# Patch convolution on 128 contraction rows with taps split over two column halves, images sent first, down projection and output by chunk, all engine orders rewritten

## The chip, the cores and the metric

The kernel runs on one core of a Trainium2 chip. The metric is the device time of one execution in microseconds, and of several executions the median. All times below are microseconds unless ns is written. The five engines are TensorE (PE, with weight loads shown apart as PEld), VectorE (DVE), ScalarE (ACT), GpSimd (POOL) and SyncE (SP, which issues most transfers).

## The reference

64 images of 96 x 96 are cut to patches of 64 x 25 with a step of 12 columns, six patches (tokens) an image; each is projected to 64 numbers, then comes GELU. Behind it stand one attention block over the six tokens of an image (with layer norms before and after) and a dense mixture of 16 experts, of which each token's two best get a weight. All in float32.

```python
def reference(x, ...):
    h = gelu(unfold(x) @ tok_weight + tok_bias)            # (64, 6, 64), 64x25 patches, step 12
    a = layernorm(layernorm(h), ln1_g, ln1_b)
    q, k, v = split(a @ qkv_w + qkv_b)
    p = softmax(q @ k.T + rel_bias) * scale
    h = h + layernorm((p @ v) @ proj_w + proj_b, ln2_g, ln2_b)
    z = layernorm(h)
    dispatch = top-2 softmax weights of (z @ gate_w + gate_b)
    hidden = silu(z @ w1[e]) * (z @ w2[e])                 # 16 experts, 64 -> 128
    return h + sum_e dispatch[e] * (hidden[e] @ w3[e])     # 128 -> 64
```

## The kernel before

The program is written for each engine by hand: `vit_tower` has one block per engine, and the engine runs its calls in the order in which they are written there. Semaphores are the only coupling. There are four image tiles of 16 images, so 96 tokens a tile, and two chunks (`c` = 0, 1) of two tiles, 192 tokens each. Nearly every helper takes a chunk, and the order of the calls says how the two chunks are interleaved.

Transfers (SP, L224 to L245): taps `tokw`, image tiles 0 and 1, `small` (all small weights in one tensor), image tiles 2 and 3, then, behind tile 3's landing, the expert weights `w12` and `w3`; at the end one transfer of the result.

Convolution. An image's columns lie split by parity: even columns on partitions 0 to 63, odd ones on 64 to 127 (64 image rows each). `pack_low` (VectorE, L471) and `pack_high` (ScalarE, L318) copy a tile to `packed`, so that for a residue `r` of 0 to 5 the same column of every block of six lies side by side; `pack_last` (L322) adds one column. Copies of the taps to `tokw2` (L316, L469) put taps `r` and `r + 6` of a parity side by side as 128 output columns. `conv` (TensorE, L746) issues for each residue two matmuls: the even parity on rows 0 to 63 to bank `ps_a`, the odd one on rows 64 to 127 to `ps_b`, 224 moving columns each (seven blocks by 32 images). The thirteenth tap is a matmul on 64 rows (L755). In the result the two tap halves lie on partitions 0 to 63 and 64 to 127, one block apart, and the parities in two banks, so that four sums are to be joined: `even_part` (ScalarE, L332: L334 with the bias, L336) copies both halves of `ps_a` to `pre`, `add_odd` (VectorE, L509: L511, L514) adds those of `ps_b`, and `to_tokens` (TensorE, L765) multiplies by a stacked identity `fold2`, which adds the halves and turns the result to token rows in `ps_c`. ScalarE's `gelu` writes `h0`.

Beside it, weight maps are prepared: `fold_maps` (L730) and `join_maps` (L738) on TensorE, `projection` (L484) and `copy_maps` (L502) on VectorE.

Attention. `stats_in`, `power` (GpSimd, L285) and `scale_in` make the normalised `y`; `y_to_T` turns it, `copy_yT` (L543) brings it to SBUF, `project` (L786) makes `Z` with the joined map `G`; then scores with a row mask, their maximum, its subtraction by matmul, the exponential, `attend` (L825), output statistics, `residual` (makes `u`), `u_to_T` (L834, two transposes), `copy_uT` (ScalarE, L382, two copies of 64 partitions), `rstd_rows` (L841), `scale_x` (makes `xT`).

Experts. `logits` (L892), `best_two`, `places`, `dispatch`, `dispatch_to_T` and `low_part` (L656) make the weights of the experts. For each unit `k` of 0 to 7 (chunk and a group of four experts): `up(0, k)` (L910) makes gates, ScalarE `silu(k)`; `spread(k)` (L941) lays the weights over the partitions in the one bank `ps_p`; VectorE `weigh(k)` (L661) multiplies them to `xT`; `up(1, k)` makes values; VectorE `hidden(k)` (L668) multiplies both. Three pairs of banks take the ups in turn, in the order of the list `UPS`; an up waits until its pair was read. `down(p)` (L924) multiplies two experts (column halves) by `w3` for all 384 tokens and adds to `ps_y`. Since both chunks of a group must be there, `down(0)` comes only behind unit 4. When all eight are done, ScalarE copies `ysum` in two halves, `fold2` matmuls (L1000) turn it, and VectorE adds the residual (L710).

`keep_clock` (L719) issues matmuls on a zeroed tile whose result nobody reads; 13 stand at the start, single ones in the attention. In a trace every float32 matmul is two records of MATMUL; a transpose is one.

## Time and profile before

| what | us |
|---|---|
| three runs | 57.42, 59.65, 60.04 |
| median | 59.65 |
| profiled execution, its own time | 57.91 |
| its span, first to last instruction | 56.1 |
| time around the span | 1.81 |

The profile is of one execution, which ran nearer to the shortest of the three. Busy shares are over the whole span. Matmuls are pipelined, so that the records of TensorE overlap each other; the distance of the starts of like records tells its pace. PEclk is the clock granted by the throttle.

### The profile page before, as it was taken

The numbers are of one execution on the slowest core, as the hardware profiler recorded it, in microseconds if no ns is written. First come the engines' busy times: TensorE is split into PE (matmuls) and PEld (weight loads), VectorE is DVE, ScalarE is ACT, GpSimd is POOL, SyncE is SP. The second block draws the span as 40 slices with busy tenths as digits, with TensorE's granted clock in tenths as the row PEclk, the third lists the DMA queues.
The fourth block names the chain that finished last, engine by engine and source line by source line (L and its number), as shares of the span: only waits on it lengthen the run. The fifth ranks groups of instructions, "written<-read, shape, count | busy, mean of one in ns | idle before, by whom it ended". The sixth has DMA issues, their size and how long they took to land.

```text
span 56.1 us, 1012 instructions
## 1 busy us (share of the span) xinstructions
PE 47.7 (85%) x356; PEld 32.1 (57%) x358; DVE 34.3 (61%) x121; ACT 22.8 (41%) x49; POOL 10.1 (18%) x29
## 2 busy tenths in 40 slices
PE   1999939994987799978999679999999999999620
PEld 0333148592743788766689347896878754544310
DVE  3404367859747776574258767999999998510040
ACT  4404468552125186066947796056355000000300
POOL 4980024000040022007305068000000000000000
PEclk9999999999999999999999999999999999999995
DMA  0789960599993000000000000000000000000003
GB/s 0 176 293 337 377 272 10 111 380 432 415 397 146 0 0 0 0 0 6 0 0 0 0 0 0 12 0 0 0 0 0 0 0 0 12 0 0 0 0 70
DMA packets 1700, 4.83 MB, mean 86 GB/s; under 512 B 544, under 2 KB 672, under 8 KB 1440
## 3 DMA queue, kind: packets, MB, share of 16 engines
q1 hardware_dynamic: 1696, 4.77, 23.7%
q8 instruction: 3, 0.05, 0.3%
q14 instruction: 1, 0.01, 0.1%
HBM read 4.67 MB, written 0.10 MB: 85 GB/s over the span
## 4 chain that ended last, share of the span: by engine, by line
PE 56%; DVE 15%; DMA 10%; ACT 9%; issue 4%; SPq 1%; DVEq 0%
PE ps_d L927 10%; DMA img<-in_img 10%; PE ps_a L759 7%; PE ps_a L919 6%; PE ps_b L919 4%; PE ps_c L919 3%; PE ps_p L947 3%; ACT sil L407 3%; ACT pre L334 2%; DVE xd L664 2%; DVE pre L514 2%; PE ps_a L755 2%; PE ps_b L789 2%; DVE u L579 2%; PE ps_c L1000 2%
## 5 line engine op out<-in xcount | busy, mean ns | idle before, releaser
L722 PE MATMUL ps_d<-warm 128*128 128x512 bf16 x20 | 8.2, 544 | 1.3 <-DVE warm L461 1.2
L759 PE MATMUL ps_a<-packed,tokw 64*128 64x224 f32 x24 | 5.7, 365 | 0.9 <-DVE packed L473 0.9
L759 PE MATMUL ps_b<-packed,tokw 64*128 64x224 f32 x24 | 5.9, 371 | 0.0
L927 PE MATMUL ps_d<-hid,w 128*64 128x384 f32 x32 | 5.8, 495 | 0.0
L288 POOL TENSOR_TENSOR rstd<-ve,half_neg 96x2 f32<-96x2 f32 x4 | 2.8, 702 | 15.8 <-DVE ve L529 10.9
L759 PEld LDWEIGHTS ps_a<-packed,tokw 64*128 64x128 f32 x24 | 4.1, 186 | 2.4 <-issue 2.4
L722 PEld LDWEIGHTS ps_d<-warm 128*128 128x128 bf16 x21 | 2.5, 125 | 4.3 <-issue 2.8
L664 DVE TENSOR_TENSOR xd<-ps_p,xT 128x384 f32<-128x384 f32 x8 | 4.4, 551 | 0.8 <-PE ps_p L947 0.7
L759 PEld LDWEIGHTS ps_b<-packed,tokw 64*128 64x128 f32 x24 | 4.1, 186 | 0.0
L439 ACT COPY ysum<-ps_d 128x192 f32<-128x192 f32 x2 | 0.5, 322 | 8.7 <-PE ps_d L927 8.7
L407 ACT ACTIVATE sil<-ps_a 128x768 f32<-128x768 f32 x4 | 3.2, 805 | 2.1 <-PE ps_a L919 2.1
L947 PE MATMUL ps_p<-dT,both 40*128 40x384 f32 x8 | 3.5, 438 | 0.6 <-DVE dT L658 0.3
L320 ACT COPY packed<-img 128x336 f32<-128x336 f32 x4 | 3.3, 828 | 1.8 <-DMA img<-in_img 1.8
L672 DVE TENSOR_TENSOR hid<-ps_c,sil 128x768 f32<-128x768 f32 x4 | 3.8, 952 | 0.2
L919 PE MATMUL ps_c<-xd,w 64*128 64x192 f32 x32 | 3.9, 335 | 0.0
L919 PE MATMUL ps_a<-xT,w 64*128 64x192 f32 x32 | 3.8, 335 | 0.0
L473 DVE COPY packed<-img 128x336 f32<-128x336 f32 x4 | 2.3, 587 | 2.3 <-DMA img<-in_img 2.3
L927 PEld LDWEIGHTS ps_d<-hid,w 128*64 128x64 f32 x32 | 2.1, 136 | 2.5 <-issue 2.5
L710 DVE TENSOR_TENSOR res<-ps_c,h 96x128 f32<-96x128 f32 x2 | 0.6, 286 | 4.1 <-PE ps_c L1000 4.1
L919 PE MATMUL ps_b<-xT,w 64*128 64x192 f32 x24 | 3.0, 336 | 0.0
L919 PEld LDWEIGHTS ps_a<-xT,w 64*128 64x128 f32 x32 | 2.9, 186 | 0.1
L407 ACT ACTIVATE sil<-ps_b 128x768 f32<-128x768 f32 x3 | 2.4, 802 | 1.2 <-PE ps_b L919 1.2
(162 smaller groups left out, 94.1 us busy)
## 6 DMA issues: line engine op xcount, KB each, us to landing
w<-in_ffn SPq DMA_DIRECT2D x2, 1024.0 KB, 6.0
img<-in_img SPq DMA_DIRECT2D x4, 344.0 KB, 5.7
w<-in_ffn SPq DMA_DIRECT2D x1, 512.0 KB, 7.9
tokw<-in_tokw SPq DMA_DIRECT2D x1, 416.0 KB, 3.7
small<-in_small SPq DMA_DIRECT2D x1, 213.0 KB, 5.6
out_dram<-res SPq DMA_DIRECT2D x1, 96.0 KB, 1.7
```

The source lines that it names most:

```text
L288: nc.gpsimd.tensor_tensor(rstd[:, k, t], ve[:, k, t], half_neg[0:TOK, t], ALU.pow).then_inc(rstd_ready, 1)
L320: nc.scalar.copy(packed_of(t, HSTEP // 2, HSTEP), columns_of(t, HSTEP // 2, HSTEP)).then_inc(high_packed, 1)
L334: nc.scalar.activation(in_tokens(pre[0:C, c, :]), blocks_of(ps_a[c])[0:C, 0:SEQ, :], ACT.Identity, bias=tokb[0:C, :]).then_inc(even_ready, 1)
L407: nc.scalar.activation(sil[:, k, :, :], ps_up[slot_of(0, k)][:, :, 0:2 * CTOK], ACT.Silu).then_inc(silu_done, 1)
L473: nc.vector.tensor_copy(packed_of(t, 0, HSTEP // 2), columns_of(t, 0, HSTEP // 2)).then_inc(low_packed, 1)
L664: nc.vector.tensor_tensor(xd[:, k, :].rearrange("p (q n) -> p q n", q=2), ps_p[:, 0:2 * CTOK].rearrange("p (q n) -> p q n", q=2), two, ALU ...
L672: nc.vector.tensor_tensor(hid[:, 2 * j:2 * j + 2, :, chunk_cols(c)].rearrange("p q h n -> p h q n"), ps_up[slot_of(1, k)][:, :, 0:2 * CTOK ...
L722: mm(free_bank[:, first:first + columns], warm[:, 0:128], warm[:, 0:columns], start=True, stop=True)
L759: last = mm(out_bank[:, 0:CIMG * BLOCKS], tokw2[rows, r, :, :].rearrange("p h d -> p (h d)"), packed[rows, c, r, 0:BLOCKS, :].rearrange("p ...
L919: last = mm(ps_up[slot_of(i, k)][:, h, q * CTOK:(q + 1) * CTOK], up_weights(i, h, 2 * j + q), xd[rows, k, q * CTOK:(q + 1) * CTOK] if i el ...
L927: last = mm(ps_y[h * C:(h + 1) * C, 0:ALL], w3_of(h * PAIRS + p), hid[:, p, h, :], start=(p == 0), stop=(p == PAIRS - 1))
L947: mm(ps_p[:, 0:2 * CTOK], both[:, j, :, :].rearrange("k h c -> k (h c)"), dT[:, c, :], start=True, stop=True).then_inc(D_psum, 1)
```

## The change

- Transfers: image tiles 0 and 1 lead, then the taps; SP then waits for tile 0 and sends tile 2, the second part of `small` and tile 3. The first part of `small` (maps) goes on ScalarE's queue. The result leaves in two halves.
- Convolution: one matmul for each residue and tap half, on all 128 rows (both parities), 64 output columns: tap half 0 to partitions 0 to 63 of `ps_a`, half 1 to partitions 64 to 127, with the moving columns shifted by a block for half 1, so 192 of them. `tokw2`, `even_part` and `add_odd` go; one `add_bias` a chunk (VectorE for 0, ScalarE for 1) writes `pre` with half the bias on both halves. `ps_b` is not used.
- `u_to_T` writes `u` transposed to both partition halves by four matmuls; `copy_uT` is one copy.
- `down(c, p)`, `copy_ysum(c)`, `out_tokens(c)` and `add_residual(c)` work by chunk; `UPS` is a new order.
- All engines' orders are rewritten; eight warm-ups stand at the start, five behind `fold_maps`.

```diff
-WARM = 11
+WARM = 8
-UPS = [(0, 0), (0, 1), (0, 2), (0, 3), (1, 0), (0, 4), (0, 5), (1, 1), (1, 2),
-       (0, 6), (1, 3), (0, 7), (1, 4), (1, 5), (1, 6), (1, 7)]
+UPS = [(0, 0), (0, 1), (0, 2), (0, 3), (0, 4), (0, 5), (0, 6), (1, 0), (0, 7),
+       (1, 1), (1, 2), (1, 3), (1, 4), (1, 5), (1, 6), (1, 7)]
...
+        def window(rows, c, r, first):
+            return packed[rows, c, r, first:first + SEQ, :].rearrange("p n b -> p (n b)")
+        def out_bank(c):
+            return ps_c[0] if c else ps_p
...
+            tile_in(0)
+            tile_in(1)
             sp.dma_start(tokw[:], tokw_in).then_inc(s_tokw, 16)
-            for t in range(CHUNK):
-                tile_in(t)
-            sp.dma_start(small[:], small_in).then_inc(s_small, 16)
-            for t in range(CHUNK, TILES):
-                tile_in(t)
+            sp.wait_ge(s_img[0], 16)
+            tile_in(2)
+            sp.dma_start(small[:, MAPS_COLS:SMALL_COLS], small_in[:, MAPS_COLS:SMALL_COLS]).then_inc(s_small, 16)
+            tile_in(3)
...
-            sp.wait_ge(res_ready, CHUNKS)
-            sp.dma_start(out_dst, res[:]).then_inc(s_out, 16)
+            for c in range(CHUNKS):
+                t = slice(c * CHUNK, (c + 1) * CHUNK)
+                sp.wait_ge(res_ready, c + 1)
+                sp.dma_start(out_dst[:, t, :], res[:, t, :]).then_inc(s_out, 16)
...
+            nc.gpsimd.tensor_scalar(tokb_half[:], tokb, 0.5, None, ALU.mult).then_inc(half_bias, 1)
...
+            nc.scalar.dma_start(small[0:C + 1, 0:MAPS_COLS], small_in[0:C + 1, 0:MAPS_COLS]).then_inc(s_maps, 16)
             nc.scalar.preload_act_table(ACT.Gelu)
-            nc.scalar.copy(tokw2[:, HSTEP // 2:HSTEP, :, :], pair_of_taps(HSTEP // 2, HSTEP)).then_inc(tokw2_ready, 1)
...
-            def even_part(c):
+            def add_bias(c):
                 act.wait_ge(conv_done, c + 1)
+                act.wait_ge(half_bias, 1)
+                nc.scalar.activation(in_tokens(pre[:, c, :]), in_blocks(ps_a[c]), ACT.Identity, bias=tokb_half[:]
+                                     ).then_inc(pre_ready, 1)
...
-                for h in range(2):
-                    nc.scalar.copy(uT[h * C:(h + 1) * C, cols], ps_o[c][0:C, UT_COL:UT_COL + CTOK]).then_inc(uT_ready, 1)
+                nc.scalar.copy(uT[:, c * CTOK:(c + 1) * CTOK], ps_o[c][:, UT_COL:UT_COL + CTOK]).then_inc(uT_ready, 1)
...
+            def copy_ysum(c):
+                act.wait_ge(down_done, c + 1)
+                nc.scalar.copy(ysum[:, chunk_cols(c)], ps_y[:, chunk_cols(c)]).then_inc(ysum_ready, 1)
...
-            def add_odd(c):
...
+            def add_bias(c):
+                dve.wait_ge(conv_done, c + 1)
+                dve.wait_ge(half_bias, 1)
+                nc.vector.tensor_scalar(in_tokens(pre[:, c, :]), in_blocks(ps_a[c]), tokb_half[:], None, ALU.add
+                                        ).then_inc(pre_ready, 1)
...
-            def conv(c, blocks):
+            def conv(c, residues):
...
+                    for h in range(2):
+                        last = mm(ps_a[c][h * C:(h + 1) * C, 0:CTOK], tokw[:, h * HSTEP + r, :], window(slice(0, 128), c, r, h),
+                                  start=(r == 0), stop=(r == HSTEP - 1 and h == 1))
                     if r == HSTEP - 1:
                         pe.wait_ge(last_packed, c + 1)
-                        mm(ps_a[c][0:C, 0:CIMG * SEQ], tokw[0:C, 2 * HSTEP, :],
-                           packed[0:C, c, 0, 2:BLOCKS + 1, :].rearrange("p n b -> p (n b)"), start=False, stop=False)
-                    for par, out_bank in ((0, ps_a[c]), (1, ps_b[c])):
-                        rows = slice(par * C, (par + 1) * C)
-                        last = mm(out_bank[:, 0:CIMG * BLOCKS], tokw2[rows, r, :, :].rearrange("p h d -> p (h d)"),
-                                  packed[rows, c, r, 0:BLOCKS, :].rearrange("p n b -> p (n b)"),
-                                  start=(r == 0), stop=(r == HSTEP - 1))
+                        last = mm(ps_a[c][0:C, 0:CTOK], tokw[0:C, 2 * HSTEP, :], window(slice(0, C), c, 0, 2),
+                                  start=False, stop=True)
...
-                    last = nc.tensor.transpose(ps_o[c][0:C, UT_COL + t * TOK:UT_COL + (t + 1) * TOK],
-                                               u[:, c * CHUNK + t, :], ident[0:TOK, 0:TOK])
+                    for h in range(2):
+                        last = mm(ps_o[c][h * C:(h + 1) * C, UT_COL + t * TOK:UT_COL + (t + 1) * TOK],
+                                  u[:, c * CHUNK + t, :], ident[0:TOK, 0:TOK], start=True, stop=True)
...
-            def down(p):
-                pe.wait_ge(hid_ready, QUADS + p // 2 + 1)
+            def down(c, p):
+                pe.wait_ge(dT_ready, CHUNKS)
+                pe.wait_ge(hid_ready, c * QUADS + p // 2 + 1)
                 for h in range(2):
-                    last = mm(ps_y[h * C:(h + 1) * C, 0:ALL], w3_of(h * PAIRS + p), hid[:, p, h, :],
+                    last = mm(ps_y[h * C:(h + 1) * C, chunk_cols(c)], w3_of(h * PAIRS + p), hid[:, p, h, chunk_cols(c)],
                               start=(p == 0), stop=(p == PAIRS - 1))
```

On VectorE before, in the front, behind the two adds of chunk 0: three instructions on the output norm's offset (`b2m`, `b2c`), the statistics, maps and `y` of chunk 0, then both adds of chunk 1, and behind them `yT` of chunk 0.

```order
L497 TENSOR_REDUCE b2m<-small 96x1
L498 TENSOR_SCALAR b2m<-b2m 96x1
L500 TENSOR_SCALAR b2c<-small,b2m 96x64
L518 BN_STATS stats<-h 96x6 x2
L521 BN_AGGR mv<-stats 96x2 x2
L529 TENSOR_SCALAR ve<-mv 96x2
L505 COPY G<-ps_d 65x65
L506 SCALAR_TENSOR_TENSOR VW<-ps_d,small,pb_row 65x129
L540 TENSOR_TENSOR y<-h,rstd 96x128
L511 TENSOR_TENSOR pre<-ps_b,pre 64x6x32
L514 TENSOR_TENSOR pre<-ps_b,pre 64x6x32
L545 COPY yT<-ps_a 64x192
```

The same place on VectorE now; the first two rows are the packing of tiles 2 and 3 and the one add of chunk 0.

```order
L479 COPY packed<-img 128x3x7x16 x2
L517 TENSOR_SCALAR pre<-ps_a,tokb_half 128x6x32
...
L521 BN_STATS stats<-h 96x6 x2
L524 BN_AGGR mv<-stats 96x2 x2
L532 TENSOR_SCALAR ve<-mv 96x2
L510 COPY G<-ps_d 65x65
L511 SCALAR_TENSOR_TENSOR VW<-ps_d,small,pb_row 65x129
L543 TENSOR_TENSOR y<-h,rstd 96x128
L537 SCALAR_TENSOR_TENSOR h0c<-h,mv,b2c 96x64 x2
L548 COPY yT<-ps_a 64x192
```

The adds of chunk 1 have left VectorE between `y` and `yT` of chunk 0 (ScalarE has one add behind `gelu(0)`), and the add of chunk 0 stands directly behind the packing of the last tile.

On TensorE now, from behind the eight first warm-ups to the first projection (`ps_b` from `yT`, `G`): the map matmuls (`lnL`), five warm-ups, all of chunk 0's convolution (`packed`, `tokw`), the joined maps, `to_tokens(0)` (`fold`), all of chunk 1's convolution.

```order
L736 MATMUL ps_p<-lnL,small 64x65 x3
L727 MATMUL ps_d<-warm 128x512 x5
L756 MATMUL ps_a<-packed,tokw 64x192 x12
L760 MATMUL ps_a<-packed,tokw 64x192
L744 MATMUL ps_d<-wT 65x65
L745 MATMUL ps_d<-projX,wT 65x129
L767 MATMUL ps_c<-fold,pre 96x64 x2
L756 MATMUL ps_a<-packed,tokw 64x192 x12
L760 MATMUL ps_a<-packed,tokw 64x192
L774 MATMUL ps_a<-ident,y 64x96 x2
L782 MATMUL ps_c<-relmask,ident 96x192
L788 MATMUL ps_b<-yT,G 65x192
```

Before, three residues of chunk 1 stood ahead of `to_tokens(0)` and three behind it, the map matmuls stood within chunk 0's convolution, and three warm-ups stood behind it.

On TensorE before, the end of the expert stage: ups from `xd`, spreads (`dT`), and downs (`hid`), of which only two groups of two matmuls stand ahead of the last up.

```order
L947 MATMUL ps_p<-dT,both 128x384
L919 MATMUL ps_a<-xd,w 128x192 x4
L947 MATMUL ps_p<-dT,both 128x384
L919 MATMUL ps_c<-xd,w 128x192 x4
L927 MATMUL ps_d<-hid,w 64x384 x2
L947 MATMUL ps_p<-dT,both 128x384
L919 MATMUL ps_b<-xd,w 128x192 x4
L927 MATMUL ps_d<-hid,w 64x384 x2
L919 MATMUL ps_a<-xd,w 128x192 x4
L927 MATMUL ps_d<-hid,w 64x384 x12
L1000 MATMUL ps_c<-fold,ysum 96x64 x4
```

The same place now; `L893` is `down`, `L902` is `out_tokens`.

```order
L884 MATMUL ps_a<-xd,w 128x192 x4
L893 MATMUL ps_d<-hid,w 64x192 x4
L921 MATMUL ps_p<-dT,both 128x384
L884 MATMUL ps_c<-xd,w 128x192 x4
L893 MATMUL ps_d<-hid,w 64x192 x4
L921 MATMUL ps_p<-dT,both 128x384
L884 MATMUL ps_b<-xd,w 128x192 x4
L893 MATMUL ps_d<-hid,w 64x192 x4
L884 MATMUL ps_a<-xd,w 128x192 x4
L893 MATMUL ps_d<-hid,w 64x192 x12
L902 MATMUL ps_p<-fold,ysum 96x64 x2
L902 MATMUL ps_c<-fold,ysum 96x64 x2
```

Two downs of half the width stand behind nearly every up; behind the last up are twelve narrow matmuls in place of twelve wide ones, of which only the last four need the last `hidden`.

## Rows read from the trace of the kernel before

**Rows 1.** The page: busy time (share of the span) and instructions of each engine.

```profile
PE 47.7 (85%) x356; PEld 32.1 (57%) x358; DVE 34.3 (61%) x121; ACT 22.8 (41%) x49; POOL 10.1 (18%) x29
```

**Rows 2.** Busy time by stage: stretch, length, engines (instructions), PEclk, DMA share, GB/s.

```profile
0.00:7.87 7.87, 5.73 (x14) 1.77 (x14) 2.88 (x11) 3.36 (x5) 3.27 (x14) 1.00 0.76 251
...
18.55:28.24 9.69, 8.97 (x68) 7.27 (x70) 5.65 (x28) 5.51 (x15) 2.22 (x5) 1.00 0.00 1
...
48.20:52.30 4.10, 4.09 (x26) 1.63 (x24) 0.96 (x1) 0.00 (x0) 0.00 (x0) 1.00 0.00 0
...
28.24:52.30 24.06, 22.94 (x194) 15.92 (x194) 17.76 (x55) 8.64 (x19) 2.89 (x6) 1.00 0.00 1
```

**Rows 3.** The chain that ended last, front part: start, us, what.

```profile
1.66 5.45 DMA img<-in_img
...
11.82 0.60 ACT pre L334
...
12.96 0.51 DVE pre L514
...
13.61 0.52 PE ps_c L768 x4
...
17.62 0.50 DVE pre L514
...
18.15 0.36 DVE yT L545
...
18.55 0.54 PE ps_b L789 x2
```

**Rows 4.** Timeline of the front: start, us, engine, line, instruction, [idle before <- releaser].

```profile
1.20 5.73 PE L722 MATMUL ps_d<-warm 128*128 128x512 bf16 x13 [1.20 <-DVE warm L461]
...
5.47 0.58 DVE L473 COPY packed<-img 128x336 f32<-128x336 f32 x1 [0.46 <-DMA img<-in_img]
...
8.56 0.60 DVE L473 COPY packed<-img 128x336 f32<-128x336 f32 x1 [0.52 <-DMA img<-in_img]
...
9.41 0.58 DVE L473 COPY packed<-img 128x336 f32<-128x336 f32 x1 [0.25 <-DMA img<-in_img]
```

**Rows 5.** Timeline, two successive convolution records of the even parity.

```profile
8.32 0.35 PE L759 MATMUL ps_a<-packed,tokw 64*128 64x224 f32 x1
...
8.51 0.35 PE L759 MATMUL ps_a<-packed,tokw 64*128 64x224 f32 x1
```

**Rows 6.** Timeline, the last downs: matmuls and two steps of weight loads.

```profile
48.20 4.09 PE L927 MATMUL ps_d<-hid,w 128*64 128x384 f32 x24
...
48.57 0.14 PEld L927 LDWEIGHTS ps_d<-hid,w 128*64 128x64 f32 x2 [0.18 <-issue]
48.90 0.14 PEld L927 LDWEIGHTS ps_d<-hid,w 128*64 128x64 f32 x2 [0.18 <-issue]
```

**Rows 7.** Timeline, `scale_in(0)` on VectorE.

```profile
16.14 0.29 DVE L540 TENSOR_TENSOR y<-h,rstd 96x128 f32<-96x128 f32 x1 [0.32 <-POOL rstd L288]
```

**Rows 8.** The page, costliest groups, `weigh` and `hidden`: busy, mean ns | idle before.

```profile
L664 DVE TENSOR_TENSOR xd<-ps_p,xT 128x384 f32<-128x384 f32 x8 | 4.4, 551 | 0.8 <-PE ps_p L947 0.7
...
L672 DVE TENSOR_TENSOR hid<-ps_c,sil 128x768 f32<-128x768 f32 x4 | 3.8, 952 | 0.2
```

**Rows 9.** The chain that ended last, expert stage and tail.

```profile
38.07 0.65 PE ps_c L919 x8
...
44.77 0.82 PE ps_d L927 x4
...
47.42 0.85 PE ps_a L919 x8
...
52.34 0.33 ACT ysum L439
...
52.80 0.88 PE ps_c L1000 x8
...
53.70 0.29 DVE res L710
```

More of the change, by code:

```diff
@@ L90, in vit_tower @@
         eps_col = sb("eps_col", [128, 1])
[L91 removed]
+        tokb_half = sb("tokb_half", [128, 1])
         lnL = sb("lnL", [C + 1, C + 1])
@@ L473, in pack_low @@
                 nc.vector.tensor_copy(packed_of(t, 0, HSTEP // 2), columns_of(t, 0, HSTEP // 2)).then_inc(low_packed, 1)
-            for t in range(CHUNK):
-                pack_low(t)
-            dve.wait_ge(s_small, 16)
+            dve.wait_ge(s_maps, 16)
             nc.vector.tensor_copy(lnL[0:C, C:C + 1], lnb).then_inc(lnL_ready, 1)
@@ L480, in _, with projection @@
                                     ).then_inc(lnL_ready, 1)
[L481 to L487 removed]
+            def projection(first):
+                if first:
+                    link(nc.vector.tensor_reduce(projm[:], projR, AX_X, ALU.add))
+                    link(nc.vector.tensor_scalar(projm[:], projm[:], 1.0 / C, None, ALU.mult))
+                    return
                 link(nc.vector.tensor_scalar(projX[:, 0:C], projR, projm[:, 0:1], None, ALU.subtract))
@@ new lines, in _ @@
+            pack_low(0)
+            projection(True)
+            pack_low(1)
+            projection(False)
+            pack_low(2)
+            pack_low(3)
+            add_bias(0)
+            centre_b2()
+            stats_in(0)
+            copy_maps()
+            scale_in(0)
+            centre_h0(0)
+            copy_yT(0)
+            copy_Z(0)
+            stats_in(1)
+            row_max(0)
+            centre_h0(1)
+            scale_in(1)
+            copy_yT(1)
+            out_sums(0)
@@ L677, in _ @@
+            copy_Z(1)
+            out_variance(0)
+            row_max(1)
+            residual(0)
+            stats_x(0)
             out_sums(1)
+            out_variance(1)
+            scale_x(0)
+            residual(1)
+            stats_x(1)
             best_two(0)
-            out_variance(1)
             places(0)
             dispatch(0)
-            residual(1)
-            stats_x(1)
+            scale_x(1)
             low_part(0)
+            best_two(1)
             weigh(0)
-            scale_x(1)
+            places(1)
@@ L930, in down, with out_tokens @@
                     last.then_inc(down_done, 1)
+            def out_tokens(c):
+                pe.wait_ge(ysum_ready, c + 1)
+                for k in range(CHUNK):
+                    t = c * CHUNK + k
+                    last = mm(out_bank(c)[0:TOK, k * C:(k + 1) * C], ysum[:, t * TOK:(t + 1) * TOK], fold2[:],
+                              start=True, stop=True)
+                last.then_inc(res_psum, 1)
             def dispatch_to_T(c):
@@ L948, in spread @@
                    start=True, stop=True).then_inc(D_psum, 1)
-            pe.wait_ge(ones_ready, 1)
+            fold_maps()
+            keep_clock(2, ps_d)
+            pe.wait_ge(s_img[1], 16)
+            keep_clock(3, ps_d)
+            pe.wait_ge(s_tokw, 16)
+            conv(0, range(HSTEP))
+            pe.wait_ge(fold_ready, 1)
+            pe.wait_ge(ones_ready, 1)
+            join_maps()
+            to_tokens(0)
+            conv(1, range(HSTEP // 2))
+            conv(1, range(HSTEP // 2, HSTEP))
+            y_to_T(0)
+            mask(0)
+            pe.wait_ge(GV_ready, 2)
+            project(0)
+            to_tokens(1)
+            values(0)
+            scores(0)
+            transposed_scores(0)
+            keep_clock(1, ps_d)
+            subtract_max(0)
+            mask(1)
+            keep_clock(1, ps_d)
+            y_to_T(1)
+            keep_clock(1, ps_d)
+            attend(0)
+            keep_clock(1, ps_d)
+            project(1)
+            values(1)
+            scores(1)
+            transposed_scores(1)
+            keep_clock(1, ps_a[0])
+            subtract_max(1)
+            keep_clock(1, ps_a[0])
+            u_to_T(0)
+            keep_clock(1, ps_d)
+            attend(1)
+            keep_clock(1, ps_a[0])
+            rstd_rows(0)
+            keep_clock(3, ps_a[0])
             pe.wait_ge(s_w[0], 16)
+            up(0, 0)
             logits(0)
-            up(0, 0)
+            u_to_T(1)
             up(0, 1)
             up(0, 2)
+            rstd_rows(1)
+            up(0, 3)
             dispatch_to_T(0)
-            u_to_T(1)
-            up(0, 3)
+            logits(1)
+            up(0, 4)
             spread(0)
-            rstd_rows(1)
+            up(0, 5)
+            up(0, 6)
             spread(1)
```

252 lines of the change are left out of this document (85 added, 167 removed).

## The prediction

> **What bounds the kernel now.** I read the engines' totals first, then a table by stage, then the chain that ended last, then the timeline at the places that the change touches. The totals [rows 1] show TensorE busy for 85% of the span, VectorE for 61%. The table by stage [rows 2] splits that. In the attention stage (18.55 to 28.24 us) TensorE is busy 8.97 of 9.69 us, but warm-up matmuls are among that. In the expert stage (28.24 to 52.30 us) it is busy 22.94 of 24.06 us: there the work itself is the limit, with VectorE (17.76 us) behind it. In the last 4.10 us of it TensorE works alone, VectorE is busy 0.96 us and ScalarE not at all.
>
> The front of the kernel is another matter. The chain [rows 3] starts with a transfer of 5.45 us (the second image tile, there at 7.11 us), goes through its packing, and then through the whole merge of the convolution: ScalarE 0.60 us, a second ScalarE copy, VectorE 0.51 us, and again for the other chunk. For chunk 1 the last such add begins at 17.62 us, and only behind it VectorE copies `yT` of chunk 0. So the first projection of the attention starts at 18.55 us, and it is this start that everything later hangs on.
>
> **The change, part by part.**
>
> *Transfers.* Before, the taps are first in the queue, and the images land at 5.47, 7.11, 8.56 and 9.41 us [rows 3, 4], where VectorE's packing starts. Now images 0 and 1 lead, the taps are third, the 84 KB of map weights come on ScalarE's queue, and tiles 2, 3 and the rest of `small` wait for image 0. By shape a tile is 344 KB and the taps are 416 KB. Before, 760 KB had to be there for the row at 5.47 us and 1104 KB for 7.11 us. Now maps and two tiles are 772 KB: estimate 5.5 us. With the taps it is 1188 KB: from 7.11 us, at the 557 KB in the 1.45 us to the next landing, 0.2 us more, so 7.3 us at worst. With fewer transfers queued behind, 6.3 us at best. I take 7.2 us. Tile 3 is still behind the same bytes: 9.4 us as before. The stop for image 0 can run the queue dry, at most 0.5 to 1 us, which I keep for the range. VectorE's wait for `s_maps` holds only `pack_low(0)` and the projection; 84 KB land before a tile does. Dropped are the two copies of the taps into `tokw2`, which cost nothing before, since the packing of image 0 stands behind them and starts when its image lands.
>
> *Convolution.* A residue costs, before, two steps of 0.19 us (the starts of like rows, [rows 5]): two row halves run beside each other with 224 columns. Now it is two column halves with 192 columns. That column halves do run beside each other is shown by the down projection [rows 6]: 24 records of 384 columns take 4.09 us, 0.34 us for each pair. So a pair of 192 columns should take 0.17 us, a chunk 12 of these, the lone tap's two records at the same rate without a partner (0.35), and a start of 0.14 (from the end of the add at 13.47 us to the first `to_tokens` record): 2.5 us. Chunk 0 starts at 7.2 and ends at 9.7 us (11.79 before, with the maps' matmuls between).
>
> *Weight loads.* The same rows show the loads: two in 0.14 us at the head of every 0.32 us, then a pause, so they are hidden there. Bounds: nothing, or 0.14 us exposed with each pair; I take nothing, since the pair's 0.17 us still covers 0.14. The Trainium skill says otherwise ("TensorE: Matmul & The Clock Gate", Part 3, The mechanism): weight loads overlap running matmuls only when the row group differs, which column halves on 128 rows never give. By that rule the down rows would have had a period of 0.46 us; they have 0.32 to 0.34, so this trace disagrees at 384 columns, and no row shows 192.
>
> *Merge.* Two ScalarE and two VectorE instructions become one: VectorE for chunk 0, ScalarE for chunk 1. By the rows of half its partitions it costs 0.50 to 0.60 us. VectorE has `pack_low(2)` and `pack_low(3)` ahead of it: 9.4 plus 0.60 for the packing is 10.0 us, later than the convolution's 9.7, so image 3 is the new limit here. Its end is 10.5 us, and `to_tokens(0)` starts at 10.65 us, against 13.61 us before. `tokb_half` needs only the small transfer that is issued ahead of tile 3, so it is hidden.
>
> *Order of the two chunks.* Before, from the start of `to_tokens(0)` at 13.61 us [rows 3] to the end of `scale_in(0)` at 16.43 us [rows 7] are 2.82 us. Now that ends at 13.5 us. Meanwhile TensorE does all of chunk 1's convolution: 10.65 + 0.5 + 2.4 = 13.55 us. So `y_to_T(0)` follows at once (estimate 0.4 us, under the 0.52 of `to_tokens`), `copy_yT(0)` no longer waits behind two adds (0.36 us), and the projection starts at about 14.4 us, against 18.55 us. Term one is **-4.15 us**. Bounds: -4.9 us (taps and tile 3 half a microsecond early), -2.8 us (tile 3 a microsecond late, loads partly bare).
>
> *Attention.* The same engines and the same instructions, some swapped: `out_sums(0)` goes ahead of `copy_Z(1)`, `attend(1)` ahead of `rstd_rows(0)`, one copy of `uT` instead of two. Chunk 0 gains about 0.3 us at the copy and loses it where `u_to_T(0)` now stands behind `subtract_max(1)` and where `scale_x(0)` stands behind `out_variance(1)`. Term two is **+0.15 us**, bounds -0.5 and +0.8.
>
> *Expert stage.* The work is not less. Splitting the down projection by chunk doubles the matmuls and halves their columns. What it can win is the idle time (1.1 us in [rows 2]) and the lonely end: now only four downs stand behind the last `hidden`. I laid the instructions end to end: ups 0.65 us [rows 9], a spread between, two downs of a chunk 0.67 (four pairs), VectorE's `weigh` 0.55 and `hidden` 0.95 [rows 8]. TensorE stays full and ends its downs about 2 us earlier counted from the first up. But the downs now stand between spreads and ups seven times over, and a change of form costs: 0.82 us for four down records behind an up, where 0.67 would do, and 0.85 us for an up behind a down, against 0.65 behind another up or a spread [rows 9]. Seven times 0.15 us gives 1.05 us back, leaving -0.9. The Trainium skill names this ("TensorEngine Tiling (Array Packing)", Tiling Modes): changing the mode drains the engine. The trace agrees, with those 0.15 to 0.2 us. Bounds of this part: -2.0 and +0.8 us.
>
> *Tail.* Before: one wait for all downs, two ysum copies, 0.88 us of matmuls, two adds, 1.70 us from 52.29 us (the end in [rows 6]) to the end of the last at 53.99 us [rows 9]. Now only chunk 1's half is left: copy 0.35, start 0.14, 0.45 of matmuls, add 0.30: 1.25 us. -0.45 us, and the second half of the output goes out alone, hidden in nothing but no longer than before.
>
> **Sum.** -4.15 + 0.15 - 0.9 - 0.45 = -5.35 us on the profiled execution, whose span is 56.1 us and whose time is 57.91 us (1.81 us around the span, kept): 52.55 us. That execution is 1.74 us below the median of the three runs (59.65), and the lowest run (57.42) lies near it. No row tells whether what made two runs longer falls away with the new front, so I add half, 0.87 us, and round: **53.5 us**; all or none of it would be 54.3 or 52.6.
>
> **Rivals.**
>
> *Bare weight loads* (the slower side). If column-half loads don't hide at 192 columns, each of 24 pairs of the convolution and 32 of the downs costs 0.14 us more (the loads of a pair, [rows 6]): 56 x 0.14 = 7.8 us, about 61.3 us, slower. It decides from 5.35 / 56 = 0.095 us per pair on. For it: nothing on record is as narrow in this form. Against: the down rows. This is the skill's rule named above.
>
> *A late queue.* Image 3 or the taps land 1 to 1.5 us late because the queue stood still. From the 53.5 us, 1.2 us more on the merge of chunk 0 makes 54.7 us. For it: the wait for image 0. Against: taps and tile 1 still fill the queue then.
>
> *A late clock.* The granted clock reads 1.00 in the first 7.87 us [rows 2], but the 13 warm-up matmuls of 512 columns there take 5.73 us, 0.44 us each [rows 4], which is the 1.2 GHz level; the convolution's 0.19 us for a step of 224 columns in two passes is the 2.4 GHz level. Now only five warm-ups stand right ahead of a convolution that starts 0.7 us earlier. If it runs at the lower level, chunk 0 takes 2.2 us more, less the 0.3 us it had to spare ahead of the merge: 53.5 + 1.9 = 55.4 us.
>
> *The tail doesn't shrink.* VectorE and the single spread bank set the pace (a spread waits for `weigh`, which waits for a spread), and the expert stage stays as long as before or 0.8 us longer, 0.9 to 1.7 us over its term: about 54.9 us.
>
> *Better packing.* The switches are hidden, and their 1.05 us stay: 52.4 us.
>
> *No effect.* The front's gain is lost again because chunk 1's attention, not chunk 0's, was the limit: 58 to 60 us. Against: the chain has `yT` of chunk 0 and its projection at 18.15 to 18.55 us [rows 3].
>
> **How the numbers follow.** Forecast 0.44 (52.6 to 54.3), late queue 0.14, late clock 0.12, tail 0.12, better packing 0.12, bare loads 0.03, no effect 0.03. From 51.0 to 56.2 us this leaves less than 2 in 10 out. Faster by over 2% (about what a measurement can tell here): 0.94; within 2%: 0.03; slower: 0.03.
>
> **What would show it.** In the changed profile, the first projection (`ps_b` from `yT` and `G`) should start at 14 to 15 us, the convolution's pairs should be 0.16 to 0.18 us apart, VectorE's add for chunk 0 should begin right behind the last packing, and from the last `hidden` to the end of the last add should be about 2 us. A pair period of 0.25 us or more, warm-up matmuls still 0.43 us apart right ahead of the convolution, or an expert stage longer than 24 us would make it wrong.

## The result and the profile after

The changed kernel takes 52.81 us, the median of 10 runs (52.41 to 54.35); the kernel before beside it takes 57.78 us (10 runs, 57.42 to 60.04). The ratio is 0.916, with a 95% interval of 0.912 to 0.920: 8.4% faster. Ratios and intervals here are made from undisturbed runs alone; where a kernel had too few of these, its single times stand instead. The profiled execution took 52.18 us with a span of 50.4 us, against 57.91 and 56.1 us before.

Totals, the engines' shares of the chain that ended last, and one costly group, from the page of the changed kernel (busy us, share of the span, instructions; for the group busy, mean ns | idle before):

```profile
PE 46.4 (92%) x400; PEld 33.8 (67%) x402; DVE 31.9 (63%) x117; ACT 20.2 (40%) x43; POOL 10.5 (21%) x30
...
PE 89%; DVE 3%; issue 2%; ACT 1%
...
L641 DVE TENSOR_TENSOR xd<-ps_p,xT 128x384 f32<-128x384 f32 x8 | 4.5, 556 | 1.8 <-PE ps_p L921 1.5
```

TensorE is now busy for 92% of the span where it was 85% [rows 1], and 89% of the chain is its own work. Its busy time fell by 1.3 us only (47.7 to 46.4) and the span by 5.7: the kernel ends earlier mainly because less time stands empty. `weigh` (L641) now waits 1.5 us for TensorE's spreads, where it waited 0.7 [rows 8]: in the expert stage VectorE stands behind TensorE, not ahead of it. By stage, same columns as [rows 2]:

```profile
0.00:6.84 6.84, 5.66 (x21) 2.26 (x23) 3.83 (x17) 3.29 (x5) 3.26 (x14) 1.00 0.73 238
13.99:23.93 9.94, 9.80 (x79) 7.87 (x81) 5.81 (x30) 5.14 (x16) 2.69 (x6) 1.00 0.28 115
23.93:47.11 23.18, 23.18 (x233) 18.23 (x233) 17.05 (x50) 8.75 (x17) 2.58 (x6) 1.00 0.01 1
47.11:48.41 1.30, 0.97 (x8) 0.76 (x8) 0.57 (x2) 0.32 (x1) 0.00 (x0) 1.00 0.00 0
```

In the expert stage TensorE's busy time equals the length of the stretch: the 1.12 us that stood empty there [rows 2] are gone. The front, from the chain that ended last (start, us, what; it answers to [rows 3]):

```profile
1.18 3.60 PE ps_d L727 x8
...
5.61 1.23 PE ps_d L727 x5
6.84 2.10 PE ps_a L756 x24
8.94 0.48 PE ps_a L760 x2
...
9.45 0.56 DVE pre L517
...
10.05 0.55 PE ps_c L767 x4
10.60 2.10 PE ps_a L756 x24
...
13.17 0.30 PE ps_a L774 x2
...
13.50 0.36 DVE yT L548
...
13.99 0.51 PE ps_b L788 x2
```

Twenty-four convolution records take 2.10 us, 0.175 us for a pair of column halves. Then one add of 0.56 us stands where four instructions stood in the merge, `to_tokens(0)` follows at 10.05 us, and TensorE computes chunk 1 while the other engines work on chunk 0. VectorE's part of it from the timeline (start, us, engine, line, instruction, [idle before <- releaser]; it answers to [rows 4, 7]):

```profile
8.87 0.58 DVE L479 COPY packed<-img 128x336 f32<-128x336 f32 x1 [0.73 <-DMA img<-in_img]
9.45 0.55 DVE L517 TENSOR_SCALAR pre<-ps_a,tokb_half 128x192 f32<-128x192 f32 x1
...
12.62 0.29 DVE L543 TENSOR_TENSOR y<-h,rstd 96x128 f32<-96x128 f32 x1 [0.45 <-POOL rstd L300]
```

The add begins with no pause behind image 3's packing, and `y` of chunk 0 is ready at 12.91 us, where it was 16.43. Of the 13 warm-ups the first eight take 0.45 us each (the 1.2 GHz level) and the last five 0.25 us. They end at 6.84 us, and the convolution starts there.

The same chain in the expert stage and the tail (answers to [rows 9]):

```profile
36.87 0.37 PE ps_p L921
37.24 0.66 PE ps_b L884 x7
37.90 0.80 PE ps_d L893 x8
...
45.01 2.10 PE ps_d L893 x24
...
48.12 0.29 DVE res L658
```

A unit is a spread, an up and two downs, 0.37 + 0.66 + 0.80 = 1.83 us, with no pause between. Behind the last up stand 2.10 us of downs, not the 4.09 of [rows 6].

### The profile page after: what moved, and what is told of

Same layout as the page of the kernel before. It is cut to its first block, busy times and chain, and to the rows that moved or that the text cites. A ratio compares the mean times of both kernels' runs of the same rounds, so it can differ in the third digit from the quotient of the medians.

```text
span 50.4 us, 1116 instructions
## 1 busy us (share of the span) xinstructions
PE 46.4 (92%) x400; PEld 33.8 (67%) x402; DVE 31.9 (63%) x117; ACT 20.2 (40%) x43; POOL 10.5 (21%) x30
## 4 chain that ended last, share of the span: by engine, by line
PE 89%; DVE 3%; issue 2%; ACT 1%
PE ps_d L893 12%; PE ps_d L727 11%; PE ps_a L884 9%; PE ps_a L756 8%; PE ps_c L884 7%; PE ps_b L884 7%; PE ps_p L921 4%; PE ps_a L727 2%; PE ps_a L760 2%; PE ps_c L800 2%; PE ps_a L793 2%; PE ps_b L820 2%; PE ps_c L767 2%; PE ps_p L736 2%; PE ps_b L788 2%
## 5 line engine op out<-in xcount | busy, mean ns | idle before, releaser
L727 PE MATMUL ps_d<-warm 128*128 128x512 bf16 x17 | 6.4, 501 | 1.2 <-DVE warm L469 1.2
L893 PE MATMUL ps_d<-hid,w 128*64 128x192 f32 x64 | 6.5, 336 | 0.0
L641 DVE TENSOR_TENSOR xd<-ps_p,xT 128x384 f32<-128x384 f32 x8 | 4.5, 556 | 1.8 <-PE ps_p L921 1.5
L893 PEld LDWEIGHTS ps_d<-hid,w 128*64 128x64 f32 x64 | 4.1, 136 | 1.7 <-issue 1.3
L756 PE MATMUL ps_a<-packed,tokw 128*64 128x192 f32 x48 | 4.3, 330 | 0.0
L756 PEld LDWEIGHTS ps_a<-packed,tokw 128*64 128x64 f32 x48 | 3.3, 137 | 0.9 <-issue 0.4
L884 PE MATMUL ps_a<-xd,w 64*128 64x192 f32 x24 | 2.9, 344 | 0.0
L649 DVE TENSOR_TENSOR hid<-ps_a,sil 128x768 f32<-128x768 f32 x3 | 2.9, 951 | 0.0
L649 DVE TENSOR_TENSOR hid<-ps_c,sil 128x768 f32<-128x768 f32 x3 | 2.8, 948 | 0.0
L884 PE MATMUL ps_a<-xT,w 64*128 64x192 f32 x24 | 2.8, 340 | 0.0
L313 POOL TENSOR_SCALAR h<-u,shift,b2m 96x64 f32<-96x64 f32 x4 | 2.4, 596 | 0.2
```

The source lines that it names most:

```text
L313: nc.gpsimd.tensor_scalar(h1[:, g, :], u[:, g, :], shift[:, g:g + 1], b2m[:, 0:1], ALU.add, ALU.add).then_inc(h1_ready, 1)
L641: nc.vector.tensor_tensor(xd[:, k, :].rearrange("p (q n) -> p q n", q=2), ps_p[:, 0:2 * CTOK].rearrange("p (q n) -> p q n", q=2), two, ALU ...
L649: nc.vector.tensor_tensor(hid[:, 2 * j:2 * j + 2, :, chunk_cols(c)].rearrange("p q h n -> p h q n"), ps_up[slot_of(1, k)][:, :, 0:2 * CTOK ...
L727: mm(free_bank[:, first:first + columns], warm[:, 0:128], warm[:, 0:columns], start=True, stop=True)
L756: last = mm(ps_a[c][h * C:(h + 1) * C, 0:CTOK], tokw[:, h * HSTEP + r, :], window(slice(0, 128), c, r, h), start=(r == 0), stop=(r == HSTE ...
L884: last = mm(ps_up[slot_of(i, k)][:, h, q * CTOK:(q + 1) * CTOK], up_weights(i, h, 2 * j + q), xd[rows, k, q * CTOK:(q + 1) * CTOK] if i el ...
```

## Experiments

The runs were made on three chips, and those of one group below share a chip and the runs of the kernel before: 57.04 us median of 9 in the first group, 57.37 of 7 in the second, 57.2 of 13 in the third.

### First group: the front

**Taps first again.** The order of the transfers undone in the changed kernel:

```diff
+            sp.dma_start(tokw[:], tokw_in).then_inc(s_tokw, 16)
             tile_in(0)
             tile_in(1)
-            sp.dma_start(tokw[:], tokw_in).then_inc(s_tokw, 16)
-            sp.wait_ge(s_img[0], 16)
             tile_in(2)
```

> The changed kernel with the taps sent first again, then the four images and the rest of the small weights without the stop for image 0 (the map weights stay on ScalarE's queue). Theory (the order of the transfers lets the convolution start early): image 1 lands at about 7.1 us as before, its packing ends at 7.7 us, the convolution starts at 7.8 us instead of 6.84 us, and everything behind it moves by the same: 52.8 + 1.0 = 53.8 us. Rival (chunk 0's merge waits for the last image anyway): only what image 3 lands later counts, 0.5 us or less: 53.3 us or below.

Measured: 52.6 us (4 runs, 52.27 to 52.79), ratio 0.926 [0.921, 0.932]. In its profile the convolution starts at 6.89 us and the projection at 14.09 us, 0.10 us later than with images first. The theory's 53.8 us missed: image 1 landed at 6.02 us and not at 7.1. The time is the rival's, but not its wait, since the add begins at 9.54 us, right behind the convolution's end (9.52) and not behind image 3. The ratio stands above the changed kernel's 0.916, on other runs of the kernel before; the third group sets both orders side by side.

**The old convolution in the new order.** The convolution by row halves with 224 columns, with `tokw2` and the merge by two engines, put back; transfers, downs and orders as changed:

```diff
-            add_bias(0)
+            add_odd(0)
...
             scale_in(0)
+            add_odd(1)
             centre_h0(0)
             copy_yT(0)
...
-                    for h in range(2):
-                        last = mm(ps_a[c][h * C:(h + 1) * C, 0:CTOK], tokw[:, h * HSTEP + r, :], window(slice(0, 128), c, r, h),
-                                  start=(r == 0), stop=(r == HSTEP - 1 and h == 1))
```

> The changed kernel with the convolution of before: the tap copies, row halves with 224 columns in two banks, and the merge by two ScalarE and two VectorE instructions a chunk, VectorE's adds of chunk 1 between y and yT of chunk 0 as before; transfers and all else as changed. Theory (the front's gain is mostly the merge and the order behind it): chunk 0's tokens 1.5 us later than in the changed kernel (11.6 instead of 10.05 us), yT of chunk 0 3.3 us later (16.8 instead of 13.5 us), so 52.8 + 3.3 = 56.1 us. Rival (the gain is mostly the early transfers): 1 us or less, 53.8 us or below.

Measured: 58.64, 59.73, 61.43 and 61.59 us. The chain of the profiled run (58.64 us):

```profile
7.50 0.38 PE ps_a L781
...
10.64 0.03 PE ps_b L781
...
10.69 0.59 ACT pre L348
...
11.31 0.50 ACT pre L350
...
11.83 0.51 DVE pre L532
...
12.39 0.55 PE ps_c L790 x4
...
16.07 0.03 PE ps_b L781
...
17.27 0.50 DVE pre L532
...
17.80 0.47 DVE h0c L552 x2
...
18.30 0.36 DVE yT L563
...
18.80 0.51 PE ps_b L811 x2
```

The projection starts at 18.80 us, 4.8 us later than in the changed kernel and about where it started before [rows 3]. By the chains of the two kernels the 4.8 us are: a convolution that starts at 7.50 and not at 6.84 us (0.66; its five warm-ups took 1.90 us and not 1.23) and takes 3.17 us where 2.58 do (0.59); 1.72 us and not 0.63 from its end to `to_tokens(0)` (1.09); 3.16 us for chunk 1's convolution where 2.57 do (0.59); and from that one's end at 16.10 us to the projection 2.70 us, where the changed kernel needs 0.82 (1.88). This last is the largest: the copy of `yT` stands on VectorE behind the adds of chunk 1, as it did before, and behind `h0c` (0.47 us). So early transfers alone don't bring the projection forward, and by this chain the one-step merge does about as much as the faster matmuls. The parts are read from one chain: form, merge and the place of the adds were put back together, and no run has the old convolution with `yT` copied ahead of chunk 1's adds. The theory had the direction but too small a size, 3.3 us for `yT` where 4.8 came. The kernel loses more behind that, in the granted clock (same columns as the table by stage):

```profile
15.50:18.80 3.30, 1.19 (x9) 0.62 (x9) 1.81 (x5) 1.08 (x2) 0.00 (x0) 1.00 0.45 184
...
22.00:24.00 2.00, 2.00 (x9) 1.44 (x9) 0.14 (x1) 0.33 (x1) 0.00 (x0) 0.50 0.00 0
```

TensorE was busy for 1.19 us of the 3.30 ahead of the projection, most of which it waited for the merge; from 22 to 24 us the clock reads 0.50, the 1.2 GHz level.

**Images first in the kernel before.** The transfer order alone, put into the old kernel, with the two copies into `tokw2` behind the packings:

```diff
-            sp.dma_start(tokw[:], tokw_in).then_inc(s_tokw, 16)
             for t in range(CHUNK):
                 tile_in(t)
+            sp.dma_start(tokw[:], tokw_in).then_inc(s_tokw, 16)
```

> The kernel before with only the transfers of the front reordered: images 0 and 1 first, then the taps, the copies of the taps moved behind the packing of image 1. Theory: image 1 is packed at 6.1 us, the taps are there at about 6.3 us and copied at 6.9 us, so the convolution starts at 7.0 us instead of 7.87 us and the kernel gains 0.5 to 0.8 us: 57.8 - 0.7 = 57.1 us. Rival (the transfers were what held the front): it gains 2 us or more, 55.8 us or below.

Measured: 57.10, 57.46, 58.95 and 59.67 us, beside 56.58 to 59.73 us of the kernel before. Its convolution starts at 6.95 us, and the projection at 17.64, where the profile of before has 18.55 [rows 3]; that profile is not of this group, and the times show no gain (57.10 and 57.46 us are the two with the granted clock at 0.99 or more). With times so far apart this one alone stays inconclusive; it agrees with the two above.

**Half the columns.** Each convolution matmul of 192 columns cut into two of 96, with a weight load for each:

```diff
+                for n0 in (0, SEQ // 2):
+                    cols = slice(n0 * CIMG, (n0 + SEQ // 2) * CIMG)
...
+                            mm(ps_a[c][h * C:(h + 1) * C, cols], tokw[:, h * HSTEP + r, :],
```

> The changed kernel with every convolution matmul cut in two of 96 moving columns, so twice the matmuls and twice the weight loads for the same products; 24 pairs of column halves a chunk instead of 12. Theory (loads run beside matmuls, but no faster than about 0.12 us for a pair, the pace of the eight-record transposes in the changed profile): 24 x 0.12 = 2.9 us instead of 2.1 us a chunk, 0.8 us twice, so 52.8 + 1.6 = 54.4 us. Rival one (loads never overlap between column halves): 0.14 + 0.08 = 0.22 us a pair, 5.2 us a chunk, 59 us. Rival two (loads hide at any width): 0.09 us a pair, about 52.9 us.

Measured: 53.22 us (4 runs, 52.89 to 53.33), ratio 0.936 [0.929, 0.942]. Its chain, its weight loads by line (xcount: duration ns min/median/max, first and last start), and those of one block of 96 columns from the timeline:

```profile
10.88 1.14 PE ps_a L757 x24
12.02 0.31 PE ps_a L761 x2
```

```profile
L757 PEld LDWEIGHTS ps_a<-packed,tokw x96: 132/137/138, 6.4 to 13.1; 128*64 128x64 f32 x96
```

```profile
10.81 1.02 PEld L757 LDWEIGHTS ps_a<-packed,tokw 128*64 128x64 f32 x24
```

A pair of 96 columns takes 1.14 / 12 = 0.095 us, just over half of 0.175, although each of its loads reads 132 to 138 ns, longer than the pair. So the loads still hide, and loads of successive pairs lie beside each other too: 24 of 137 ns each stand within 1.02 us. Neither my 0.12 us nor the bare loads hold; rival two does, with its 0.09 us a pair. A chunk takes 2 x (1.14 + 0.31) = 2.9 us where 2.57 do, 0.18 us of it in the pairs and 0.15 in the lone tap.

### Second group: downs and warm-ups

**Wide downs.** The down projection with 384 columns for both chunks again, two downs in the last places among the ups and six behind the last:

```diff
-                    last = mm(ps_y[h * C:(h + 1) * C, chunk_cols(c)], w3_of(h * PAIRS + p), hid[:, p, h, chunk_cols(c)],
+                    last = mm(ps_y[h * C:(h + 1) * C, 0:ALL], w3_of(h * PAIRS + p), hid[:, p, h, :],
```

> The changed kernel with the down projection of before: eight downs over all 384 tokens, six of them behind the last up, one wait for all, both halves of the sums copied behind them. Theory (the split by chunk fills TensorE and leaves a short end): the six downs make about 4 us alone at the end and the tail is 0.4 us longer; minus the form switches saved, the kernel is 1.2 us slower than the changed one, 54.0 us. Rival (TensorE has the same work and was the limit either way): 0.4 us slower or less, 53.2 us or below.

Measured: 54.89 us (4 runs, 54.48 to 55.13), ratio 0.961 [0.953, 0.969]. By stage and, in the second row, in the middle of it:

```profile
24.82:49.54 24.72, 22.90 (x200) 16.17 (x200) 16.76 (x50) 8.43 (x16) 2.57 (x6) 1.00 0.01 1
36.00:44.00 8.00, 6.20 (x53) 4.29 (x53) 6.55 (x11) 0.50 (x1) 0.00 (x0) 1.00 0.00 0
```

```profile
45.50 4.04 PE ps_d L893 x24
```

TensorE has 0.28 us less to do than in the changed kernel (22.90 against 23.18 us), and the stage is 1.54 us longer: 1.80 of the 8.00 us in its middle stand empty, where VectorE (6.55 us) sets the pace, and then 4.04 us of downs come in which VectorE has nothing left. The tail (49.54 to 51.16 us) is 0.32 us longer as well. The remaining 0.9 us of this profile's span lie in the front, where image 3 landed later (its packing starts at 9.85 us), and are not the downs'. So splitting by chunk buys filling, 1.9 us of it; the theory's 1.2 us was too small. The stage is also 0.66 us longer than in the kernel before (24.06 us, [rows 2]), which had wide downs in another order of ups: in these profiles the new order pays only with the split.

**Grouped downs.** Chunk 0's downs in two groups of four and chunk 1's in one of eight behind the last up, for fewer changes of form:

```diff
-            down(0, 0)
-            down(0, 1)
             spread(4)
             up(1, 3)
-            down(0, 2)
-            down(0, 3)
+            for p in range(4):
+                down(0, p)
```

> The changed kernel with the downs in fewer groups: chunk 0's in two groups of four instead of four groups of two, chunk 1's all behind the last up. The same matmuls, with three groups and about six changes of form fewer. Theory (a change between row halves and column halves costs 0.13 to 0.2 us of TensorE, and TensorE is full): 0.5 us faster, 52.3 us. Rival (VectorE's chain of weigh and hidden takes over in between): no change or slower.

Measured: 52.53 us (4 runs, 52.32 to 52.64), ratio 0.920 [0.914, 0.925]. Chain, and the stage:

```profile
41.03 1.45 PE ps_d L893 x16
...
44.52 2.75 PE ps_d L893 x32
```

```profile
24.06:47.27 23.21, 22.89 (x233) 18.53 (x233) 16.77 (x50) 8.75 (x17) 2.58 (x6) 1.00 0.01 1
```

Sixteen records in one group take 1.45 us where two groups of eight take 1.60, and TensorE's busy time falls by 0.29 us. The stage is 23.21 us all the same (23.18): 0.32 us now stand empty, in three pauses behind `weigh`: twice a spread waits for it to free the one spread bank, and the last up for its `xd`. A change of form costs something, but taking it away gains nothing here: the 0.5 us of the theory didn't come, and the rival held.

**No warm-ups ahead of the convolution.**

```diff
             fold_maps()
-            keep_clock(2, ps_d)
-            pe.wait_ge(s_img[1], 16)
-            keep_clock(3, ps_d)
             pe.wait_ge(s_tokw, 16)
```

> The changed kernel without the five warm-up matmuls (and the wait for image 1) between the map matmuls and the convolution. Theory: the convolution of chunk 0 starts at about 6.2 us instead of 6.84 us, but chunk 0's merge stands behind the packing of image 3 (9.45 us), so nothing is gained, 52.8 us; with the clock at its lower level for longer, a part of chunk 0's convolution takes double, up to 1.3 us lost. Rival (TensorE's start sets the front): 0.6 us gained, 52.2 us.

Measured: 52.72, 53.54, 53.56 and 54.38 us. The profile is that of the 54.38 us (stretches, then a row of the timeline and one of the chain):

```profile
9.00:11.00 2.00, 0.84 (x8) 0.60 (x8) 1.51 (x6) 1.34 (x3) 1.17 (x4) 1.00 0.37 55
...
13.00:15.00 2.00, 2.00 (x14) 1.12 (x10) 0.68 (x3) 0.00 (x0) 0.16 (x1) 0.50 1.03 434
```

```profile
6.36 2.17 PE L756 MATMUL ps_a<-packed,tokw 128*64 128x192 f32 x24 [1.03 <-DMA tokw<-in_tokw]
...
11.18 3.51 PE ps_a L756 x24
```

The convolution begins earlier, at 6.36 us, behind the landing of the taps and at full pace (2.17 us for its 24 records), and wins nothing, since the add still waits for image 3's packing. TensorE then stands empty for more than half of the stretch from 9 to 11 us, the clock falls to 0.50, and chunk 1's 24 records take 3.51 us and not 2.10. So the clock was lost behind chunk 0's convolution and not, as expected, within it. The mean granted clock of the 53.54 and 53.56 us reads 1.00: what made those longer stays open.

**No warm-ups in the attention.** All nine calls of `keep_clock` between `transposed_scores(0)` and the first up left out, eleven matmuls; three of the calls:

```diff
             transposed_scores(0)
-            keep_clock(1, ps_d)
...
             attend(1)
-            keep_clock(1, ps_a[0])
             rstd_rows(0)
-            keep_clock(3, ps_a[0])
```

> The changed kernel without the eleven warm-up matmuls between the first projection and the first up. Theory (TensorE's own queue is the chain there, five of them stand on it with 0.22 us each): 0.8 us faster, 52.0 us, the other matmuls at the same pace. Rival one (what they cover are waits): no change. Rival two (they hold the clock): matmuls in the attention at half pace, more than 1 us slower, 53.8 us or above.

Measured: 51.98, 54.92, 57.75 and 58.08 us. The profile (54.92 us):

```profile
22.00:24.00 2.00, 1.07 (x6) 0.94 (x8) 1.46 (x8) 1.80 (x5) 1.18 (x2) 0.86 0.00 0
24.00:26.00 2.00, 2.00 (x13) 1.50 (x11) 0.89 (x6) 0.70 (x1) 0.85 (x2) 0.50 0.00 0
```

```profile
23.61 1.65 PE ps_a L884 x8
```

Behind a stretch with TensorE busy 1.07 of 2.00 us the clock reads 0.50, and an up of eight records takes 1.65 us, not 0.85. One execution of the four escaped that (mean granted clock 1.00) and was the shortest of all that were measured, where the theory had it (52.0 us); the other three, at 0.94, 0.88 and 0.88, are rival two. With the warm-ups, two of the changed kernel's ten executions read 0.96 and 0.97 and the others 0.99 or more. So the warm-ups cost about what the theory said, and they hold the clock in most executions.

### Third group: is there anything better

The changed kernel once more, and the taps-first kernel of the first group beside it:

> The changed kernel once more, on the chip of the next three. Theory: its ratio to the kernel before is the same as at first, 0.91 to 0.92; the start of chunk 0's merge moves with the landing of image 3, which lay between 8.4 and 9.8 us in the runs so far, by up to 0.9 us.

> The changed kernel with the taps first and no stop for image 0 (as in the first experiment), beside the changed kernel on one chip. Theory (the order of these transfers is worth nothing in the changed kernel, since the warm-up matmuls end at 6.8 us either way and image 3 lands no later): within 0.3 us of the changed kernel. Rival (images first is part of the gain): 0.5 to 1.0 us slower.

Measured: 52.48 us (6 runs, 52.33 to 52.76) and 52.65 us (6 runs, 52.48 to 52.96), ratios 0.921 [0.916, 0.926] and 0.923 [0.918, 0.928]. The two medians are 0.17 us apart, less than the intervals tell. The theory's reason did not hold, though. First a row from the chain of the changed kernel in this group, then three from that of the taps-first kernel:

```profile
14.14 0.51 PE ps_b L788 x2
```

```profile
1.65 5.05 DMA img<-in_img
...
7.57 2.13 PE ps_a L755 x24
...
14.75 0.51 PE ps_b L787 x2
```

With the taps first, image 1 lands at 6.70 us and holds the last three warm-ups and with them the convolution, until 7.57 us; with images first, the convolution starts at 6.38 us and the add waits for image 3's packing (9.11 to 9.69 us). These two profiled executions (52.93 and 52.33 us) are 0.6 us apart, at the projection as at the end. So the order moves the wait to another transfer, and over six executions nearly nothing is left of it.

Two more on top of the taps-first kernel: the add of chunk 0 ahead of `pack_low(3)`, and with that also three of the attention's warm-ups left out:

```diff
             pack_low(2)
-            pack_low(3)
             add_bias(0)
+            pack_low(3)
...
-            keep_clock(1, ps_d)
             y_to_T(1)
-            keep_clock(1, ps_d)
             attend(0)
-            keep_clock(1, ps_d)
             project(1)
```

> Taps first as above, and VectorE's add for chunk 0 moved ahead of its packing of image 3. Theory (image 3's landing and chunk 0's convolution end together, and in slower landings image 3 holds the merge): 0.1 us faster than the run with the taps first where image 3 is early, up to 0.8 us where it is late, so 0.3 us faster in the median than the changed kernel. Rival (TensorE's own queue is the front's limit): no change.

> As the run with the merge first, without the first three warm-up matmuls that the chain of the changed kernel shows in the attention (the two around the second transposition of y and the one ahead of the second projection); the seven behind them stay. Theory (they stand on TensorE's chain with 0.22 us each, and the wait that TensorE has in that place is shorter than the ones that follow later): 0.3 to 0.5 us faster than the run with the merge first, the clock as before. Rival (any warm-up less lets the clock fall): granted clock 0.5 in a stretch of the attention, 2 us slower or more in some executions.

Measured: 52.64 us (6 runs, 52.6 to 52.88), ratio 0.924 [0.919, 0.929], and 52.67 us (6 runs, 52.21 to 54.39), ratio 0.920 [0.914, 0.926]. In the first of them the add starts at 9.85 us, 0.02 us behind the convolution's end and ahead of the last packing (10.25 us), but that convolution itself started at 7.21 us, behind image 1 (6.34 us), so nothing is won. In the second the stretch from the first projection to the first up is 9.60 us against 9.93 in the changed kernel's repeat, and one execution of six took 54.39 us, with a mean granted clock of 1.00, which doesn't show what made it longer. None of these beats the changed kernel.

## Why the prediction was right

The forecast was 53.5 us (51.0 to 56.2) and 0.94 for faster; 52.81 us came out, 0.7 us below. Point by point:

- **The front** (-4.15 us) measured 18.55 to 13.99, -4.56 us. The pair was forecast at 0.17 us and measured 0.175; the convolution ends at 9.42 us (forecast 9.7), since it started at 6.84 us and not 7.2. What it started behind was the warm-ups and not, as forecast, the taps, which were there before (6.36 us without the five warm-ups). The lone tap costs 0.48 us where I took 0.35. The add was forecast to begin right behind image 3's packing, at 10.0 us: it does, at 9.45 us, because that image landed 0.5 us earlier. By the taps-first runs and the old convolution the source is the convolution's form with its merge and the place of the `yT` copy, taken together, and not the early images; how it divides among the three is read from one chain. That convolution and packing ended within 0.03 us of each other (9.42 and 9.45) was luck.
- **Chunk 1 beside chunk 0.** `y` of chunk 0 ends at 12.91 us and not 13.5, so at `y_to_T(0)` it is TensorE's own convolution of chunk 1 that comes last (13.17 us); I had the two level.
- **Attention** (+0.15): 9.94 against 9.69 us, +0.25.
- **Expert stage** (-0.9): 24.06 to 23.18 us, -0.88. The net is right, but its two parts were both too large. I took 2 us of packing less 1.05 us for changes of form. Measured are 1.12 us of empty time gone and only 0.24 us more of TensorE's work (22.94 to 23.18). Seven changes at 0.15 us overstate it, although a group of eight down records does take 0.80 us, where eight of the 32 in the grouped run take 0.69.
- **Tail** (-0.45): 1.70 to 1.30 us, -0.40. From the end of the last `hidden` (46.02 us) to that of the last add are 2.4 us, forecast about 2.
- **The basis.** The four terms, forecast at -5.35 us, measured -5.59. The sum on the profiled execution gave 52.55 us, and 52.18 came. The half of the gap to the median that I added (0.87 us) was the step that missed: the median of three runs stood high, and over 10 runs it is 57.78 us, beside the profiled execution's 57.91. Without it the forecast would have been within 0.3 us of the measured median. The 5.73 us between the two profiled executions are themselves more than the ratio's 8.4%, 4.9 us, gives, so a part of the pairwise agreement is luck.

Of the rivals, bare weight loads fell: 0.175 us per pair here and 0.095 at half the columns. The rule of the Trainium skill ("TensorE: Matmul & The Clock Gate", Part 3, The mechanism) that loads overlap only across row groups does not describe these column halves; the downs of before and both widths of the convolution disagree. The late clock didn't come: by the last five warm-ups TensorE ran at 0.25 us for 512 columns. The late queue didn't come in this execution, but in the profiles of kernels that keep its order of packings and transfers image 3's packing starts between 8.9 and 9.9 us, and the projection moves with it: 14.88 us in the run with wide downs, where that packing starts at 9.85 us. The tail did shrink. Better packing (52.4 us) is the rival nearest in time, but its mechanism didn't come: the expert stage gained the 0.9 us of the forecast and not 1.95, and with fewer switches TensorE saved 0.29 us of work and the kernel no time. No effect fell too: the attention took 0.25 us more, and the rest of the front's gain stayed.

What stays open: what moves the landing of the images between executions; why the five warm-ups take 1.23 us in one profile and 1.90 in another; and how many of the attention's warm-ups are needed, since one execution without them took 51.98 us.

## What to carry to other kernels

Shorten the dependent chain between two matmul stages before shortening the matmuls: one add in place of four instructions on two engines, and the copy for one chunk ahead of the merge of the other, were worth more here than the faster convolution (3.0 and 1.2 us by the chain of the run with the old convolution). A matmul split by chunk costs TensorE a little and lets it start sooner, which pays wherever another engine feeds it: 0.28 us more work bought 1.9 us. And sum up from the profiled execution: a median of three runs was no better basis than one profile.

## What the runs showed of the hardware that I had not expected

- Weight loads of 64 columns, 137 ns each, hide behind column halves on 128 rows at 192 moving columns (0.175 us per pair) and even at 96 (0.095 us per pair, shorter than one load; 24 loads within 1.02 us). The length of a load's record is not its price.
- In two profiles the granted clock dropped to 0.50 behind a stretch in which TensorE was busy 0.84 or 1.07 of 2.00 us, and the same instructions then took nearly twice as long for some microseconds (an up 1.65 and not 0.85 us). With the warm-up matmuls eight of ten executions of the changed kernel kept it. It varies between executions of one kernel: 51.98 to 58.08 us without the attention's warm-ups.
- Taking away work that seems useless, warm-ups or changes of form, bought nothing in any run's median: TensorE's 0.29 us were given back in waits for `weigh`, and in the two profiles without warm-ups (54.38 and 54.92 us) a slower clock cost more than the warm-ups had.
